# Decays of the state spread over partitions through memory, and the scan's mask written by ScalarE

## Chip, cores and metric

One core of one Trainium2 chip runs the kernel. The metric is the device time of one execution in microseconds; three runs of the kernel before gave 542.21, 542.33 and 542.66 us, median 542.33.

## What is computed

The input x has 1024 tokens of 512 features. A Mamba-2 layer with four heads of 128 features and a gated MLP (1792 hidden features) follow with residuals, then a layer norm, a second gated MLP (1376 hidden features) and another layer norm. All inputs are float32. The change lies in the scan of the Mamba layer, whose chunks have 128 tokens:

```python
dt = jax.nn.softplus(dt + dt_bias)
A = -jnp.exp(A_log)
a = (dt * A)...                        # per token and head
cs = jnp.cumsum(a, axis=-1)            # inside a chunk of 128
Ldec = jnp.where(tri, jnp.exp(cs[..., :, None] - cs[..., None, :]), 0.0)
att = jnp.einsum('bchqn,bchkn->bchqk', Cc, Bc) * Ldec
Yd = jnp.einsum('bchqk,bchkp->bchqp', att, Xdt)
dec_end = jnp.exp(cs[..., -1:] - cs)
states = jnp.einsum('bchq,bchqn,bchqp->bchpn', dec_end, Bc, Xdt)
g = jnp.exp(cs[..., -1])
S = g * S + st                         # from chunk to chunk
Yo = jnp.einsum('bchqn,bchpn,bchq->bchqp', Cc, prev, jnp.exp(cs))
Y = Yd + Yo + D * xh
```

The mask `tri`, the decay from the chunk's start `exp(cs)` and its last value `g` are what the change touches.

## The kernel before

Everything is in SBUF; each engine has its own queue of instructions, written out by hand, and semaphores order them. A queue runs strictly in the written order, so an instruction that waits holds up all behind it on its engine.

**Stages.** The tokens are two halves of four chunks. First the input is normed and transposed and the 11 tiles of the input projection are computed for half 0 (0 to 43 us: `project(0, i)`). Then comes the scan over the eight chunks (43 to 134 us), into which the tiles of half 1's projection are put: `BETWEEN` names the iteration and place of each (`fill(it, place)` on TensorE, `leave_between` on ScalarE). Behind the scan are the two MLPs (134 to 534 us). Float32 weights and activations are split in a rounded part and a rest, and each product is three matmuls (`three`, L517 to L521).

**One iteration of the scan on TensorE** (L718 to L736) is scores(it+1), a projection tile, mix(it), more tiles, out_proj(it-1), h2_t(it-2) and bx_t(it+2). In iteration 2 the projection tiles are 6, 7, 8, 9 and 10; in iterations 3 to 6 there are none.

**Decays.** Softplus runs on VectorE in 16 small steps per half (`softplus`, L1333); the semaphore `soft` counts them, 16 after half 0 and 32 after half 1. On VectorE softplus(1) stands at the end of iteration 1, behind y_rest(1), taps(1, 2), hidden(0) and taps(1, 3). GpSimd multiplies the triangle with a (`tri_times_a`, L435, tile r_hl). scores(n) (L601) writes into bank B_D the mask (L612: -1e30 where masked, times an identity) and adds two matmuls with `strict` (L615): the exponents of Ldec. Into B_E it writes two matmuls with a matrix of ones (L621): cs of each token, the same in every partition. Then the C·B products go to B_S (L625). ScalarE (`exps`, L942) makes decay from B_D, carry from B_E, and copies carry's last column (carry_last). GpSimd (`decays`, L447) makes to_end and ce = carry times C; VectorE makes att (`attention`, L1359) and updates the state with carry_last (`update_state`, L1392, L1398). mix(n) (L628) reads state, ce, att and xs.

**Banks.** The transposes of the time steps of both halves (`dt_t`, L574) go to B_D as well, so scores(2) waits until VectorE has read them (L610, released by L1328). `leave` (L906) empties the projection's banks on ScalarE (L928, L930, L933), and `split_pair` (L876, L879) rounds weights.

**The other engines in iterations 3 to 6.** ScalarE: exps(it+1), scale_x(it+1), y_hi(it), square_hid(it-1) (L892), h2_hi(it-2), bx_copy(it+2). GpSimd: tri_times_a(it+2), decays(it+1), then the rms and the residual sum of hid(it-1). VectorE: h2_norm(it-2), attention(it+1), y_gate(it), update_state(it), y_rest(it), hidden(it-1), h2_lo(it-2).

Of the kernel before, what the change touches and what calls it, by code (L numbers as in the profile page):

```python
# [69 lines left out]
def build(nc, rests, x, pairs, firsts_w, units, downs, cols, rows, ln2, out):  # L70
    ctx = ExitStack()
    with ctx:
# [19 lines left out]
        ident_r = sb("ident_r", [P, P], F32R)  # L92
        never_f = sb("never_f", [P, P])
        never = sb("never", [P, H, P], F32R)
        ones = sb("ones", [P, P], F32R)
# [17 lines left out]
        a_hl = sb("a_hl", [P, NHALF, CPH, 2, H], F32R)  # L113

        to_end = sb("to_end", [P, 2, H])
        carry_last = sb("carry_last", [P, 2, H])
# [12 lines left out]
        with ExitStack() as former:  # L129
# [11 lines left out]
            carry = attn("carry", [P, H, P])  # L141
# [27 lines left out]
        down_lo = sb("down_lo", [P, 2, DM], F32R)  # L169

# [25 lines left out]
        def x_bank(c):  # L196

            return [B_E, B_O, B_Y, B_ST][c] if c < CPH else [B_E, B_O][c % 2]

# [21 lines left out]
        def heads(b):  # L221
# [18 lines left out]
        cin_rdy, halo_rdy, tap_dve, conv_rdy, car_pre = map(  # L240
            sem, ("cin_rdy", "halo_rdy", "tap_dve", "conv_rdy", "car_pre"))
        dtt_ps, dt_sum, soft, dt_exp = map(sem, ("dtt_ps", "dt_sum", "soft", "dt_exp"))
        bxt_ps, bx_rdy = sem("bxt_ps"), sem("bx_rdy")
        r_rdy, s_ps, d_ps, e_ps, dec_exp, car_exp, end_rdy = map(
            sem, ("r_rdy", "s_ps", "d_ps", "e_ps", "dec_exp", "car_exp", "end_rdy"))
# [142 lines left out]
        def _(pool):  # L388
# [9 lines left out]
            pool.memset(state[:, :, :], 0.0).then_inc(zeroed, 1)  # L398
            pool.wait_ge(zeroed, 7)
# [35 lines left out]
            def tri_times_a(n):  # L435

                half, c = divmod(n, CPH)
                pool.wait_ge(soft, SOFT_STEPS * (half + 1))
                wait(pool, e_ps, n)
                pool.tensor_tensor(  # L440
                    r_hl[:, :, :, :].rearrange("p s h q -> p (s h) q"),
                    tri[:, :].rearrange("p (a q) -> p a q", a=1).to_broadcast([P, 2 * H, P]),
                    a_hl[:, half, c, :, :].bitcast(F32).rearrange("p s (h a) -> p (s h) a", a=1)
                        .to_broadcast([P, 2 * H, P]),
                    ALU.mult).then_inc(r_rdy, 1)

            def decays(n):  # L447
# [6 lines left out]
                pool.wait_ge(car_exp, n + 1)  # L454
                wait(pool, y_ps, n)
                pool.tensor_tensor(ce[:, :, :], carry[:, :, :],
# [59 lines left out]
        def _(pe):  # L516
# [57 lines left out]
            def dt_t(half):  # L574

                pe.wait_ge(in_free, half * IN_COUNT + 1)
                wait(pe, dec_exp, 2 * half)
                for c in range(CPH):
                    last = pe.transpose(B_D[:, c * P:c * P + 2 * H], dt_row[0:2 * H, c * P:(c + 1) * P],
# [21 lines left out]
            def scores(n):  # L601
# [273 lines left out]
        def _(act):  # L875
# [65 lines left out]

            def exps(n):  # L942
# [4 lines left out]
                act.wait_ge(e_ps, n + 1)  # L947
                wait(act, ce_rdy, n)
# [863 lines left out]
```

## Time and profile before

| | |
|---|---|
| median of three runs | 542.33 us |
| the profiled execution, whole | 542.38 us |
| its span, first to last instruction | 540.7 us |
| mean granted TensorE clock | 0.996 |
| TensorE busy | 527.1 us, 97% |
| VectorE busy | 446.3 us, 83% |
| ScalarE busy | 331.1 us, 61% |
| GpSimd busy | 90.3 us, 17% |

The profile is of one execution. PE is TensorE, PEld its weight loads, DVE VectorE, ACT ScalarE, POOL GpSimd, SPq SyncE's queue of transfers. Matmuls are pipelined, so a recorded duration (0.39 us for 512 columns) is longer than the distance to the next one (0.23); the chain of waits shows the latter. An arrow in square brackets names what ended the idle time ahead of an instruction.

### The profile page before, as it was taken

What the parts mean: (1) busy time and instruction counts of PE and PEld (TensorE: products, weight loads), DVE (VectorE), ACT (ScalarE), POOL (GpSimd) and SP (SyncE); (2) the same over time, 40 slices, a digit from 0 to 9 for tenths busy, and PEclk for the clock granted to TensorE, in tenths of its full rate; (3) what the DMA queues carried; (4) which work ended last, traced back from release to release, by engine and by line L of the source; (5) the groups of instructions that cost most, each with busy time, mean ns of one, the idle gap of its engine ahead of it and who ended that gap; (6) DMA issues with size and microseconds to landing.
All of it is one profiled execution on the core that took longest, in us unless ns stands there. A gap on an engine that the chain in (4) does not pass through costs nothing.

```text
span 540.7 us, 8831 instructions
## 1 busy us (share of the span) xinstructions
PE 527.1 (97%) x3278; PEld 462.4 (86%) x3278; DVE 446.3 (83%) x664; ACT 331.1 (61%) x522; POOL 90.3 (17%) x138
## 2 busy tenths in 40 slices
PE   7998999999999999999999999999999999999995
PEld 6885677777778999999999999999999988999983
DVE  4995879877778989879887898889978999978765
ACT  6787757654745656555667655566576665576642
POOL 5305322574300000000050000000500000140003
PEclk9999999999999999999999999999999999999998
DMA  8545522100301433222233322223333224322602
GB/s 269 172 145 195 175 79 98 61 0 1 136 21 68 167 118 113 82 84 82 110 118 116 118 80 80 82 113 118 116 118 102 84 69 158 108 61 106 213 2 78
DMA packets 14298, 56.96 MB, mean 105 GB/s; under 512 B 1840, under 2 KB 1840, under 8 KB 11184
## 3 DMA queue, kind: packets, MB, share of 16 engines
q1 hardware_dynamic: 14256, 56.40, 30.1%
q8 instruction: 26, 0.43, 0.3%
q14 instruction: 16, 0.13, 0.1%
HBM read 51.67 MB, written 4.72 MB: 104 GB/s over the span
## 4 chain that ended last, share of the span: by engine, by line
PE 91%; DVE 3%; issue 2%; DMA 1%; POOL 1%; ACT 1%; SPq 0%; POOLq 0%; DVEq 0%; ACTq 0%
PE bank L519 28%; PE bank L521 28%; PE bank L520 27%; PE bank L526 2%; PE bank L635 1%; PE bank L639 1%; PE bank L625 1%; PE bank L645 1%; DMA resid<-in_x 1%; PE bank L621 1%; DMA pair_raw<-in_pairs 1%; PE bank L615 1%; DVE xbc L1315 0%; DVE att L1368 0%; DVE bn L1652 0%
## 5 line engine op out<-in xcount | busy, mean ns | idle before, releaser
L519 PE MATMUL bank<-t_hi,pair_hi 128*128 128x256 f32 x276 | 78.1, 283 | 1.6 <-issue 0.9
L521 PE MATMUL bank<-t_hi,pair_lo 128*128 128x256 f32 x276 | 77.4, 281 | 0.0
L520 PE MATMUL bank<-t_lo,pair_hi 128*128 128x256 f32 x276 | 77.3, 280 | 0.0
L519 PE MATMUL bank<-down_hi,g_hl 128*128 128x512 f32 x196 | 76.8, 392 | 0.1
L521 PE MATMUL bank<-down_hi,g_hl 128*128 128x512 f32 x196 | 76.7, 391 | 0.0
L520 PE MATMUL bank<-down_lo,g_hl 128*128 128x512 f32 x196 | 76.6, 391 | 0.0
L519 PE MATMUL bank<-act_hi,pair_hi 128*128 128x512 f32 (+1 forms) x204 | 73.0, 358 | 0.1
L521 PE MATMUL bank<-act_hi,pair_lo 128*128 128x512 f32 (+1 forms) x204 | 69.7, 342 | 0.0
L520 PE MATMUL bank<-act_lo,pair_hi 128*128 128x512 f32 (+1 forms) x204 | 69.5, 341 | 0.0
L1029 ACT ACTIVATE down_hi<-down_raw 128x1024 fp32r<-128x1024 f32 (+1 forms) x23 | 24.0, 1042 | 70.8 <-PE bank L521 70.8
L1516 DVE TENSOR_TENSOR pair_lo<-pair_raw,pair_hi 128x1024 fp32r<-128x1024 f32 x48 | 58.4, 1218 | 0.0
L474 POOL TENSOR_SCALAR rstd<-mv 128x1 f32<-128x1 f32 x12 | 5.3, 445 | 303.4 <-DVE mv L1654 302.6
L1104 ACT ACTIVATE pair_hi<-pair_raw 128x1024 fp32r<-128x1024 f32 x48 | 50.7, 1057 | 7.1 <-PE bank L521 6.6
L519 PEld LDWEIGHTS bank<-t_hi,pair_hi 128*128 128x128 f32 x276 | 51.9, 188 | 2.5 <-issue 1.3
L520 PEld LDWEIGHTS bank<-t_lo,pair_hi 128*128 128x128 f32 x276 | 52.0, 188 | 0.0
L521 PEld LDWEIGHTS bank<-t_hi,pair_lo 128*128 128x128 f32 x276 | 52.0, 188 | 0.0
L519 PE MATMUL bank<-act_hi,raw_hi 128*128 128x256 f32 x184 | 51.6, 280 | 0.0
L521 PE MATMUL bank<-act_hi,raw_lo 128*128 128x256 f32 x184 | 51.4, 279 | 0.0
L520 PE MATMUL bank<-act_lo,raw_hi 128*128 128x256 f32 x184 | 51.3, 279 | 0.0
L1464 DVE TENSOR_TENSOR down_lo<-down_raw,down_hi 128x1024 fp32r<-128x1024 f32 (+1 forms) x23 | 27.5, 1195 | 27.9 <-ACT down_hi L1029 27.9
L519 PEld LDWEIGHTS bank<-act_hi,pair_hi 128*128 128x128 f32 x204 | 38.4, 188 | 7.1 <-issue 2.2
L520 PEld LDWEIGHTS bank<-act_lo,pair_hi 128*128 128x128 f32 x204 | 38.4, 188 | 6.2 <-issue 1.2
(201 smaller groups left out, 1329.5 us busy)
## 6 DMA issues: line engine op xcount, KB each, us to landing
raw<-in_units SPq DMA_DIRECT2D x24, 1024.0 KB, 4.7
down_raw<-in_downs SPq DMA_DIRECT2D x22, 512.0 KB, 3.3
pair_raw<-in_pairs SPq DMA_DIRECT2D x14, 512.0 KB, 4.5
pair_rests<-pair_lo SPq DMA_DIRECT2D x5, 512.0 KB, 5.1
pair_lo<-pair_rests SPq DMA_DIRECT2D x5, 512.0 KB, 3.3
resid<-in_x SPq DMA_DIRECT2D x8, 256.0 KB, 5.3
down_raw<-in_firsts_w SPq DMA_DIRECT2D x8, 256.0 KB, 3.1
out<-resid SPq DMA_DIRECT2D x8, 256.0 KB, 3.0
```

The costliest lines, as they stand in the source:

```text
L519: pe.matmul(dst, w_hi, m_hi, start=start, stop=False, skip_group_check=shared)
L520: pe.matmul(dst, w_hi, m_lo, start=False, stop=False, skip_group_check=shared)
L521: return pe.matmul(dst, w_lo, m_hi, start=False, stop=stop, skip_group_check=shared)
L526: last = pe.transpose(dst[:, k * P:(k + 1) * P], src[:, k * P:(k + 1) * P], ident[:, :])
L615: last = pe.matmul(B_D[:, :], strict[:, :], flat(r_hl[:, i, :, :]), start=False, stop=i == 1)
L621: last = pe.matmul(B_E[:, :], ones[:, :], flat(r_hl[:, i, :, :]), start=i == 0, stop=i == 1)
L625: pe.matmul(B_S[:, :], xbc[:, half, 1, tok], xbc[:, half, 2:CONV, tok], start=True, stop=True)\
L635: pe.matmul(B_Y[:, h * P:(h + 1) * P], state[:, h, :], ce[:, h, :], start=h == 0, stop=False, skip_group_check=True)
L1029: act.activation(down_of(u)[1], down_of(u)[0], ACT.Copy).then_inc(dhi, 1)
L1104: act.activation(pair_hi[:, part, :, :, :].rearrange("p j k f -> p (j k f)"), pair_raw[:, part, :, :, :].rearrange("p j k f -> p (j k f)") ...
L1464: dve.tensor_tensor(down_of(u)[2], down_of(u)[0], f32(down_of(u)[1]), ALU.subtract)\
L1516: dve.tensor_tensor(pair_lo[:, part, :, :, :].rearrange("p j k f -> p (j k f)"), pair_raw[:, part, :, :, :].rearrange("p j k f -> p (j k f)"),
```

## The change

L612's matmul goes: ScalarE copies the mask from `never_f` into B_D ahead of the scores, and the scores' two matmuls add to it. So that TensorE adds in place of overwriting, one matmul writes B_D once with start, after projection tile 3 of half 0. The two matmuls of L621 go: once per half, TensorE computes cs for the four chunks and four heads at once as 16 partitions of 128 columns (`running_sums`), ScalarE takes the exponential and sends it to memory (`decays_from_start`), and for each chunk but the first it loads it back into all 128 partitions (`load_carry`). `carry` has two buffers, and its last column is read in place. ce(0) isn't computed, and the state of chunk 0 is copied. The transposed steps of half 1 go to B_E.

The core of the diff (signatures, renamed views, semaphores and buffers left out):

```diff
@@ gpsimd
-            pool.memset(state[:, :, :], 0.0).then_inc(zeroed, 1)
             def tri_times_a(n):
-                wait(pool, e_ps, n)
+                wait(pool, d_ps, n)
             def decays(n):
...
                     .then_inc(end_rdy, 1)
-                pool.wait_ge(car_exp, n + 1)
+                if n == 0:
+                    return
+                pool.wait_ge(carry_in[n % 2], 16 * ((n + 1) // 2))
+                pool.wait_ge(conv_rdy, (half + 1) * CONV)
                 wait(pool, y_ps, n)
@@ tensor
             def dt_t(half):
                 pe.wait_ge(in_free, half * IN_COUNT + 1)
-                wait(pe, dec_exp, 2 * half)
+                if half:
+                    pe.wait_ge(from_start_rdy, 1)
...
             def scores(n):
-                wait(pe, dec_exp, n)
                 if n == 0:
-                    pe.wait_ge(dt_sum, 2)
-                    pe.wait_ge(ones_rdy, 4)
+                    pe.wait_ge(ones_rdy, 2)
                     pe.wait_ge(xn_rdy, NCH)
-                if n == 2:
-                    pe.wait_ge(dt_sum, 5)
-                pe.matmul(B_D[:, :], ident_r[:, :], flat(never[:, :, :]), start=True, stop=False)
+                pe.wait_ge(mask_rdy, n + 1)
                 pe.wait_ge(r_rdy, n + 1)
                 for i in range(2):
-                    last = pe.matmul(B_D[:, :], strict[:, :], flat(r_hl[:, i, :, :]), start=False, stop=i == 1)
+                    last = pe.matmul(B_D[:, :], strict[:, :], flat(r_hl[:, i, :, :]), start=False, stop=i == 1,
+                                     skip_group_check=True)
                 last.then_inc(d_ps, 1)
-                if n == 0:
-                    pe.wait_ge(xt_lo, NCH)
-                wait(pe, car_exp, n)
-                for i in range(2):
-                    last = pe.matmul(B_E[:, :], ones[:, :], flat(r_hl[:, i, :, :]), start=i == 0, stop=i == 1)
-                last.then_inc(e_ps, 1)
...
+            def running_sums(half):
+                pe.wait_ge(soft, SOFT_STEPS * (half + 1))
+                if half == 0:
+                    pe.wait_ge(xt_lo, NCH)
+                else:
+                    pe.wait_ge(dt_sum, 5)
+                for i in range(2):
+                    last = pe.matmul(B_E[0:CPH * H, 0:P], a_hl[:, half, i, :, :].rearrange("p c h -> p (c h)"), tri_r[:, :], start=i == 0, stop=i == 1)
+                last.then_inc(sums_ps, 1)
             def mix(n):
-                    pe.wait_ge(ce_rdy, n + 1)
+                    pe.wait_ge(ce_rdy, n)
...
+                if i == 3:
+                    pe.wait_ge(ones_rdy, 2)
+                    pe.wait_ge(dt_sum, 2)
+                    pe.matmul(B_D[:, :], tri_r[:, :], act_hi[:, 0, 0, :], start=True, stop=True).then_inc(bank_set, 1)
...
             scores(0)
-            pe.wait_ge(xt_lo, NCH)
+            running_sums(0)
...
                 if it + 1 < NCH:
                     scores(it + 1)
+                if it == 2:
+                    running_sums(1)
                 fill(it, 0)
@@ scalar
+            def mask(n):
+                if n == 0:
+                    act.wait_ge(masks, 4)
+                    act.wait_ge(bank_set, 1)
+                else:
+                    act.wait_ge(dec_exp, n)
+                act.activation(heads(B_D), never_f[:, :].rearrange("p (a q) -> p a q", a=1).to_broadcast([P, H, P]),
+                               ACT.Copy).then_inc(mask_rdy, 1)
+            def decays_from_start(half):
+                act.wait_ge(sums_ps, half + 1)
+                wait(act, scratch_in, 16 * half)
+                act.activation(from_start[:, :], B_E[0:CPH * H, 0:P], ACT.Exp).then_inc(from_start_rdy, 1)
+                act.wait_ge(from_start_rdy, half + 1)
+                act.dma_start(scratch[half].rearrange("c (h q) -> (c h) q", h=H), from_start[:, :]).then_inc(scratch_in, 16)
+            def load_carry(n):
+                half, c = divmod(n, CPH)
+                act.wait_ge(scratch_in, 16 * (half + 1))
+                wait(act, ce_rdy, n - 2)
+                wait(act, st_rdy, n - 1)
+                act.dma_start(carry[:, n % 2, :, :].rearrange("p h q -> p (h q)"),
+                              scratch[half, c:c + 1].to_broadcast([P, H * P])).then_inc(carry_in[n % 2], 16)
             def exps(n):
...
                 act.activation(decay[:, :, :], heads(B_D), ACT.Exp).then_inc(dec_exp, 1)
-                act.wait_ge(e_ps, n + 1)
-                wait(act, ce_rdy, n)
-                act.activation(carry[:, :, :], heads(B_E), ACT.Exp).then_inc(car_pre, 1)
-                act.wait_ge(car_pre, n + 1)
-                wait(act, st_rdy, n - 1)
-                act.activation(carry_last[:, n % 2, :], carry[:, :, P - 1], ACT.Copy).then_inc(car_exp, 1)
+                if n + 1 < NCH:
+                    mask(n + 1)
...
+                if i == 4:
+                    mask(0)
...
             leave_between(-1, 4)
+            decays_from_start(0)
             scale_x(0)
             bx_copy(1)
+            load_carry(1)
             for it in range(NCH):
                 if it + 1 < NCH:
                     exps(it + 1)
+                if it == 2:
+                    decays_from_start(1)
                 leave_between(it, 0)
...
                     bx_copy(it + 2)
+                    load_carry(it + 2)
@@ vector
             def update_state(n):
                 dve.wait_ge(st_ps, n + 1)
-                dve.wait_ge(car_exp, n + 1)
-                wait(dve, st_rdy, n)
+                if n == 0:
+                    dve.tensor_copy(state[:, :, :], heads(B_ST)).then_inc(st_rdy, 1)
+                    return
+                dve.wait_ge(carry_in[n % 2], 16 * ((n + 1) // 2))
+                dve.wait_ge(st_rdy, n)
...
-                                                    scalar=carry_last[:, n % 2, h:h + 1],
+                                                    scalar=carry[:, n % 2, h, P - 1:P],
...
             dve.tensor_copy(strict[:, :], strict_f[:, :]).then_inc(ones_rdy, 1)
-            dve.tensor_copy(ident_r[:, :], ident[:, :]).then_inc(ones_rdy, 1)
-            dve.tensor_scalar(ones[:, :], strict_f[:, :], 0.0, 1.0, ALU.mult, ALU.add).then_inc(ones_rdy, 1)
-            dve.tensor_copy(never[:, :, :], never_f[:, :].rearrange("p (a q) -> p a q", a=1)
-                            .to_broadcast([P, H, P])).then_inc(ones_rdy, 1)
+            dve.tensor_copy(tri_r[:, :], tri[:, :]).then_inc(ones_rdy, 1)
```

## Rows read from the trace of the kernel before

**Rows 1.** The page, share of busy time, TensorE.

```profile
PE 527.1 (97%) x3278; PEld 462.4 (86%) x3278; DVE 446.3 (83%) x664; ACT 331.1 (61%) x522; POOL 90.3 (17%) x138
```

**Rows 2.** The chain of waits, chunk 7's scores: start us, us, what.

```profile
122.70 0.23 PE bank L612
122.93 0.47 PE bank L615 x2
123.40 0.46 PE bank L621 x2
123.86 0.86 PE bank L625 x2
```

**Rows 3.** The timeline, 46 to 50 us: start us, us, engine, line, instruction.

```profile
46.19 1.06 ACT L879 ACTIVATE pair_hi<-pair_raw 128x1024 fp32r<-128x1024 f32 x1 [1.51 <-DMA pair_raw<-in_pairs]
...
49.33 0.59 ACT L949 ACTIVATE carry<-bank 128x512 f32<-128x512 f32 x1
...
49.49 0.50 PE L612 MATMUL bank<-never,ident_r 128*128 128x512 f32 x1 [1.41 <-ACT decay L946]
```

**Rows 4.** The timelines of TensorE and ScalarE, 60 to 62 us.

```profile
60.45 0.47 PE L612 MATMUL bank<-never,ident_r 128*128 128x512 f32 x1 [0.58 <-DVE dv L1328]
...
60.55 0.22 ACT L940 ACTIVATE dv<-dv 128x16 f32<-128x16 f32 x1 [3.20 <-DVE dv L1330]
...
61.39 0.77 ACT L930 ACTIVATE xbc<-bank,cols_b 128x512 f32<-128x512 f32 x1
```

**Rows 5.** The timelines of VectorE and TensorE, 73 to 84 us.

```profile
73.89 0.69 DVE L1389 TENSOR_TENSOR y_hl<-y,y_hl 128x512 fp32r<-128x512 f32 x1 [2.62 <-ACT y_hl L974]
...
77.34 2.32 DVE L1315 SCALAR_TENSOR_TENSOR xbc<-cin,cols_b,xbc 128x512 f32<-128x512 f32 x3
...
83.90 0.17 DVE L1356 TENSOR_TENSOR a_hl<-a_c,a_hl 128x16 fp32r<-128x16 f32 x1
...
77.58 1.02 PE L625 MATMUL bank<-xbc 128*128 128x512 f32 x2
```

**Rows 6.** Busy time and granted clock in stretches; below, TensorE's timeline, 5 to 9 us.

```profile
48.00:49.40 1.40, 0.08 (x1) 0.00 (x0) 0.00 (x0) 1.39 (x3) 0.00 (x0) 1.00 0.57 108
...
534.00:534.50 0.50, 0.13 (x1) 0.00 (x0) 0.47 (x3) 0.22 (x1) 0.38 (x2) 1.00 0.00 0
...
536.00:536.50 0.50, 0.00 (x0) 0.00 (x0) 0.50 (x1) 0.32 (x2) 0.26 (x1) 0.57 1.01 385
...
5.50 1.06 PE L694 MATMUL bank<-ident 128*128 128x128 f32 x4
...
8.11 0.66 PE L526 MATMUL bank<-ident,normed 128*128 128x128 f32 x4 [0.45 <-DVE normed L1297]
```

**Rows 7.** The timeline, 92 to 127 us.

```profile
92.26 0.60 ACT L933 ACTIVATE zs<-bank 128x512 f32<-128x512 f32 x1 [0.24 <-PE bank L521]
...
114.39 0.48 PE L612 MATMUL bank<-never,ident_r 128*128 128x512 f32 x1
...
117.18 0.63 ACT L892 ACTIVATE junk<-hid 128x512 bf16<-128x512 f32 x1 [1.36 <-DVE hid L1408]
...
122.45 0.48 PE L612 MATMUL bank<-never,ident_r 128*128 128x512 f32 x1
...
123.46 1.11 DVE L1398 SCALAR_TENSOR_TENSOR state<-state,carry_last,bank 128x128 f32<-128x128 f32 x4
...
124.71 1.13 PE L635 MATMUL bank<-ce,state 128*128 128x128 f32 x8
...
126.24 0.63 ACT L892 ACTIVATE junk<-hid 128x512 bf16<-128x512 f32 x1 [1.36 <-DVE hid L1408]
```

**Rows 8.** Transfers: tile, issuer, count, size, us from issue to landing.

```profile
ln_b<-in_ln SPq DMA_DIRECT2D x1, 256.0 KB, 5.0
```

**Rows 9.** The timelines of VectorE and GpSimd, 50 to 52 us.

```profile
50.68 1.39 DVE L1375 TENSOR_TENSOR att<-att,dskip_diag 128x512 f32<-128x512 f32 x1
...
50.24 1.28 POOL L456 TENSOR_TENSOR ce<-carry,xbc 128x512 f32<-128x512 f32 x1 [0.53 <-ACT carry_last L952]
```

More of the change, by code:

```diff
@@ L67, with build @@
 ATANH = [1.0 / (2 * n + 1) for n in range(8)]
-def build(nc, rests, x, pairs, firsts_w, units, downs, cols, rows, ln2, out):
+def build(nc, rests, scratch, x, pairs, firsts_w, units, downs, cols, rows, ln2, out):
     ctx = ExitStack()
@@ L91, in build @@
         strict = sb("strict", [P, P], F32R)
-        ident_r = sb("ident_r", [P, P], F32R)
+        tri_r = sb("tri_r", [P, P], F32R)
         never_f = sb("never_f", [P, P])
-        never = sb("never", [P, H, P], F32R)
-        ones = sb("ones", [P, P], F32R)
+        from_start = sb("from_start", [CPH * H, P])
         ln_b = sb("ln_b", [P, DM])
@@ L140, in build @@
             decay = attn("decay", [P, H, P])
-            carry = attn("carry", [P, H, P])
+            carry = attn("carry", [P, 2, H, P])
             ce = attn("ce", [P, H, P])
@@ L169, in build @@
         down_lo = sb("down_lo", [P, 2, DM], F32R)
+        sb("space", [P, H * P])
         g1_hl = sb("g1_hl", [P, 2, 2, HT], F32R)
@@ L198, in x_bank, with steps_bank @@
             return [B_E, B_O, B_Y, B_ST][c] if c < CPH else [B_E, B_O][c % 2]
+        def steps_bank(half):
+            return B_E if half else B_D
         def h2_bank(n):
@@ L438, in tri_times_a @@
                 pool.wait_ge(soft, SOFT_STEPS * (half + 1))
-                wait(pool, e_ps, n)
+                wait(pool, d_ps, n)
                 pool.tensor_tensor(
[L441 to L444, printed above, removed]
+                    r_hl[:, :, :, :],
+                    tri[:, :].rearrange("p (a b q) -> p a b q", a=1, b=1).to_broadcast([P, 2, H, P]),
+                    a_hl[:, half, :, c, :].bitcast(F32).rearrange("p s (h a) -> p s h a", a=1)
+                        .to_broadcast([P, 2, H, P]),
                     ALU.mult).then_inc(r_rdy, 1)
@@ L576, in dt_t @@
                 pe.wait_ge(in_free, half * IN_COUNT + 1)
-                wait(pe, dec_exp, 2 * half)
+                if half:
+                    pe.wait_ge(from_start_rdy, 1)
                 for c in range(CPH):
-                    last = pe.transpose(B_D[:, c * P:c * P + 2 * H], dt_row[0:2 * H, c * P:(c + 1) * P],
+                    last = pe.transpose(steps_bank(half)[:, c * P:c * P + 2 * H], dt_row[0:2 * H, c * P:(c + 1) * P],
                                         ident[0:2 * H, 0:2 * H])
@@ L1325, in dt_bias_sum @@
                 v, e = dv[:, 0, :, :], dv[:, 1, :, :]
-                dve.tensor_tensor(v, heads(B_D)[:, :, 0:H], per_head(dtb_b[:, :]), ALU.add).then_inc(dt_sum, 1)
+                steps = heads(steps_bank(half))
+                dve.tensor_tensor(v, steps[:, :, 0:H], per_head(dtb_b[:, :]), ALU.add).then_inc(dt_sum, 1)
                 dve.wait_ge(dt_sum, 3 * half + 1)
-                dve.tensor_tensor(v, heads(B_D)[:, :, H:2 * H], v, ALU.add).then_inc(dt_sum, 1)
+                dve.tensor_tensor(v, steps[:, :, H:2 * H], v, ALU.add).then_inc(dt_sum, 1)
                 dve.wait_ge(dt_sum, 3 * half + 2)
@@ L1354, in softplus @@
                 step(dve.tensor_tensor(a, dt, per_head(neg_a[:, :]), ALU.mult))
-                step(dve.tensor_copy(a_hl[:, half, :, 0, :], a))
-                step(dve.tensor_tensor(a_hl[:, half, :, 1, :], a, f32(a_hl[:, half, :, 0, :]), ALU.subtract))
+                step(dve.tensor_copy(a_hl[:, half, 0, :, :], a))
+                step(dve.tensor_tensor(a_hl[:, half, 1, :, :], a, f32(a_hl[:, half, 0, :, :]), ALU.subtract))
                 assert done[0] == SOFT_STEPS * (half + 1)
@@ L1808 @@
     rests = nc.dram_tensor("pair_rests", (IN_PAIRS, P, 2, KT, P), F32, kind="Internal").ap()
-    build(nc, rests, *args, out)
+    scratch = nc.dram_tensor("decays_of_state", (NHALF, CPH, H * P), F32, kind="Internal").ap()
+    build(nc, rests, scratch, *args, out)
     result = run_bass_kernel_spmd(nc, [arrays], core_ids=[0])
```

24 lines of the change are left out of this document (12 added, 12 removed).

## The prediction, as it was put on record before the changed kernel was timed

> **What bounds the kernel now.** I read the shares of the engines first. The reader sees TensorE busy for 97% of the span [rows 1]; whatever takes matmuls off it, or makes it wait, moves the end unless a wait elsewhere swallows it. In the chain of waits I then looked at the scan, from 43 to 134 us. For one chunk TensorE pays 0.23 us for the mask (L612), 0.47 for the two of L615, 0.46 for the two of L621, and 0.86 for the two of L625 [rows 2]. The change removes L612 and L621: 0.23 + 0.46 = 0.70 us a chunk after rounding, 5.6 us for eight chunks, if every one is worth its length. So I read the timeline around each chunk for what TensorE would meet earlier, and the queues' order for what it must newly wait for.
>
> **Start of the scan, chunks 0 to 2.** One new matmul of 512 columns stands after tile 3 of the first half (it sets B_D): +0.23 by the pitch of L612 [rows 2]. The first fixed point comes at 49.49: there TensorE had waited 1.41 us for ScalarE's exponential of chunk 0, and ScalarE had itself been late because a transfer landed only at 46.19 [rows 3]. That transfer is issued behind the end of a projection, so it moves with the 0.23. ScalarE now writes the next mask between that exponential and the scores of chunk 1. No row shows ScalarE writing 512 columns into a bank; the nearest is its exponential out of one, 0.59 [rows 3]. I take 0.6 (bounds 0.4 and 0.9). Then chunk 1's two matmuls start some 0.6 us after chunk 0's exponential, where before 0.23 of L612 stood, and L621 is gone: +0.23 +0.6 -0.70 is about zero. Chunks 0 and 1 together bring nothing (bounds -0.5 and +0.4). In chunk 2 TensorE waited 0.58 us for L1328, since the steps of the second half lay in the scores' bank; they move to B_E, so that wait goes, and so do 0.70 us of matmuls. But a stall that goes shows what is late next: project(1, 3), behind these scores, writes the bank that ScalarE empties at L930, ending at 61.39 + 0.77 = 62.16, and ScalarE is held by L940, which waits for VectorE [rows 4]. TensorE reached project(1, 3) at 60.45 + 0.23 + 0.47 + 0.46 + 0.86 = 62.5, and would now at 61.2. So only about 0.4 is gained by that. VectorE's own chain before it gets shorter by a little: its addition beside GpSimd's product for chunk 0 ended after 1.39 us, while GpSimd's product took 1.28 [rows 9], and that product, never used for chunk 0, is dropped. I take -0.5 for chunks 0 to 2 (bounds -1.3 and +0.2).
>
> **The new wait, the largest term.** running_sums(1) is put into TensorE's queue straight after scores(3), and it waits for all 32 steps of softplus, that is for the second half. Before, only GpSimd's r_hl(4) waited for these, and its reader, scores(4), stands a whole iteration further down the queue. TensorE ends scores(3) at 77.58 + 0.87 = 78.4, but L1356, the last step, ends at 83.90 + 0.17 = 84.07 [rows 5]. VectorE works from 73.89 to there without a gap (y_rest, a convolution, hidden(0), another convolution, then softplus) [rows 5], so it can't come much sooner. It begins when ScalarE has y, which follows project(1, 4), so the chain moves with the -0.5. TensorE arrives at 78.4 - 0.5 - 0.7 (chunk 3) = 77.2; softplus is done at 83.6, with the signal 83.7. **Stall: +6.4** (bounds 5.2, if VectorE meets less of GpSimd, and 7.2). Behind it in TensorE's queue is the rest of its work; ScalarE, waiting for the sums in decays_from_start(1), holds up only leave(1, 6), which needs TensorE anyway. The two small matmuls of 128 columns with a filled and drained array: +0.25 (bounds 0.1 and the 0.47 of L615). The first half's pair costs the same but lies ahead of the 1.41 us in which TensorE waits anyway [rows 3].
>
> **TensorE's clock.** At the end of the trace TensorE's last matmul ends at 534.13; the mean granted clock of 536.0 to 536.5 is 0.57, so it fell to its lower level (1.2 GHz) at about 536.07, 1.9 us later. In the idle 1.4 us of 48.0 to 49.4 it had stayed at 1.00 [rows 6]. A stall of 6.4 us is over three times that 1.9. What a slow stretch costs, the start shows: the column reads 1.00 there, but four transposes took 1.06 at 5.50, and 0.66 at 8.11 [rows 6]; the first figure is that of the half pace, and so they run at half pace until about 6.5, from 1.60 on, 5 us. Half of 5 us is lost: **+2.5** (bounds 0, as at 48 us, and 3.5, when the slow stretch is 7 us). The Trainium skill, TensorE: Matmul & The Clock Gate, part 1, has the array's clock halved after an idle stretch and full again only later. By that rule the stretch behind this stall is slow, and the term stands; by the column of granted clock at the start alone it would be zero, and the sum 547.6.
>
> **Chunks 4 to 7.** Gross, -4 x 0.70 = -2.8. But TensorE's pace there is 8.06 us a chunk (L612 at 114.39 and 122.45), and the loop over the other engines runs at 9.06: L892 at 117.18 and 126.24 [rows 7]. That loop is hid -> square -> GpSimd's rms, sum, r_hl, to_end -> ScalarE's xs and y_hi -> VectorE's y_rest -> hid, and the change leaves every member of it. At chunk 6 it has used up the slack: update_state ends at 123.46 + 1.11 = 124.57, mix(6) starts at 124.71 [rows 7]. The loop hangs on TensorE at L933 (92.26, idle before it ended by TensorE) [rows 7], behind the stall, so it moves with the stall and not with chunks 4 to 6. After mix(6) nothing is removed from TensorE any more. So TensorE runs into mix(5) and mix(6) early and waits: I take -0.2 of the -2.8 (bounds -2.8, if the loop shortens as much, and +0.5).
>
> **The transfers and ScalarE.** Each chunk ScalarE loses an exponential and a copy and gains a mask and one issue of a transfer; by [rows 3] these are level, and after chunk 3 it has idle time before xs. The nearest transfer is ln_b, 256 KB repeated over partitions, 5.0 us to landing [rows 8]. load_carry is issued one to two iterations, 8 to 16 us, ahead of the mix that reads it, so I cost it at nothing; its cover is that distance. For chunk 1 ScalarE waits for the small write to memory first; a wait of up to the 5.0 us of ln_b delays the exponential of chunk 1, which VectorE reads only after the rests of two output weights. At the full 5 us, up to 1 us comes on top, before the softplus, and is in the upper end.
>
> **Sum**, against the profiled execution's own time, 542.38 (span 540.7 and 1.7 around it; 0.05 above the median of the runs, so no correction): -0.5 -0.7 +6.4 +0.25 +2.5 -0.2 = +7.75: **550.1 us**.
>
> **Rivals.**
> 1. The stall comes but the clock holds, or comes back at once. For it: 1.4 us of idleness left it at 1.00. Against: the fall at 536.07. +5.25: 547.6. Chance 0.14.
> 2. The loop gives way, because chunks 4 to 7 leave GpSimd and VectorE fewer collisions or it had slack that I don't see; the -2.8 is kept with clock loss: 547.5. Chance 0.13. (Both 1 and 2: 545.0, inside these chances.)
> 3. The transfers are late: each carry lands after its product is due, and GpSimd, in order, delays the loop by about 1 us in each of three chunks: 553. For it, 5.0 us of ln_b; against, the distance. Chance 0.06.
> 4. Faster: the softplus is covered. One mechanism: VectorE would have to finish it by the 77.2 at which TensorE arrives, 6.4 us earlier than I place it. Then stall and clock loss are away: -0.5 -0.7 +0.25 -0.2 = -1.15, 541.2, or 538.6 with the -2.8. Against it is VectorE's unbroken work from 73.89. Chance 0.04.
> My case (stall, slow clock, loop holding) has 0.63.
>
> **How the numbers follow.** My case alone spans 548.3 to 552.3 by the bounds of the stall and clock. The range 546.5 to 552.8 takes in rivals 1 and 2 and leaves out 4, most of 3 and the pair of 1 and 2. Above or below 0.2% (1.1 us, about what can be told here): only rival 4 is faster, 0.04; 0.01 for within, 0.95 slower.
>
> **What would show it.** In the changed profile: TensorE idle about 6 us before the running sums' second matmul, released by VectorE's last softplus step; granted clock near 0.5 for some us behind it; no L612/L621; no wait for L1328 in chunk 2, but one for ScalarE's emptied bank; short waits of TensorE before mix(5) and mix(6), released by the state update; pace of 9 us between squares as before; ce never released late by a transfer. Wrong if the idle time before these sums is under 4 us, if the clock stays up, or if the chunks after it come at 7.4 us each.

## The result, and the profile after

The changed kernel takes 549.96 us (median of four runs, 549.04 to 552.03), the kernel before 542.27 us (four runs, 541.49 to 542.66). The ratio is 1.0149, interval 1.0117 to 1.0181: slower by about 7.7 us. The profiled execution took 549.41 us, span 547.7, against 542.38 and 540.7 before: 7.0 us of span to explain. TensorE's line on the page and the granted clock in 40 slices:

```profile
PE 524.7 (96%) x3259; PEld 459.4 (84%) x3259; DVE 444.7 (81%) x659; ACT 330.7 (60%) x516; POOL 86.8 (16%) x136
...
PEclk9998997999999999999999999999999999999999
```

TensorE is busy for 2.4 us less than in [rows 1], yet the span is longer: the time lies in waits and in the clock (slices of 13.7 us; the 8 is the fourth, 41 to 55 us, the 7 the seventh, 82 to 96 us). The list of TensorE's waits (total, times, longest) names them:

```profile
PE bank L637 <- DVE a_hl L1405: 6.2, 1, 6.2
PE bank L621 <- ACT bank L968: 2.0, 1, 2.0
...
PE bank L647 <- DVE state L1450: 1.2, 2, 0.6
...
PE bank L527 <- ACT xbc L949: 0.7, 1, 0.7
```

L637 is running_sums, L621 scores (L615 before), L647 mix (L635 before), L527 to L529 a projection. The timeline around the first wait, chunk 0's exponential onward:

```profile
49.20 0.60 ACT L991 ACTIVATE decay<-bank 128x512 f32<-128x512 f32 x1
49.83 0.60 ACT L968 ACTIVATE bank<-never_f 128x512 f32<-128x512 f32 x1
...
50.48 0.93 PE L621 MATMUL bank<-r_hl,strict 128*128 128x512 f32 x2 [2.04 <-ACT bank L968]
...
51.12 0.35 ACTq L976 DMA_DIRECT2D decays_of_state<-from_start  x1
...
52.72 0.35 ACTq L984 DMA_DIRECT2D carry<-decays_of_state  x1
...
56.43 0.41 PE L588 MATMUL bank<-ident,dt_row 8*128 8x8 f32 x4
```

Between chunk 0's exponential and TensorE's next matmul the mask (0.60 us) now lies on the path. The idle time is 2.04 us where it was 1.41 [rows 3]. Granted clock in stretches (the column before the last two; the first pair is TensorE's busy time):

```profile
50.00:50.50 0.50, 0.02 (x1) 0.02 (x1) 0.50 (x3) 0.50 (x2) 0.07 (x1) 1.00 0.92 328
50.50:51.00 0.50, 0.50 (x2) 0.28 (x2) 0.50 (x2) 0.50 (x2) 0.00 (x0) 0.84 1.02 377
51.00:54.00 3.00, 3.00 (x6) 1.65 (x6) 2.97 (x4) 2.42 (x8) 2.07 (x2) 0.50 0.37 139
54.00:54.50 0.50, 0.50 (x3) 0.37 (x2) 0.50 (x2) 0.42 (x1) 0.10 (x1) 0.75 0.56 193
81.50:82.00 0.50, 0.00 (x0) 0.00 (x0) 0.50 (x1) 0.00 (x0) 0.50 (x1) 0.56 0.01 4
82.00:85.00 3.00, 0.00 (x0) 0.00 (x0) 2.59 (x13) 0.00 (x0) 0.54 (x1) 0.50 0.00 0
85.00:88.25 3.25, 2.90 (x9) 2.32 (x10) 3.15 (x4) 0.27 (x1) 2.50 (x2) 0.50 0.03 8
88.25:88.50 0.25, 0.25 (x2) 0.24 (x1) 0.25 (x1) 0.00 (x0) 0.00 (x0) 0.73 0.00 0
```

The clock fell twice: at about 50.84, with TensorE already at work again, until about 54.25; and at about 81.56, inside the large stall, until about 88.38. So 3.4 us of work in the first stretch and 3.0 in the second ran at 1.2 GHz. The large stall itself:

```profile
78.14 1.02 PE L626 MATMUL bank<-xbc 128*128 128x512 f32 x2
...
85.12 0.17 DVE L1405 TENSOR_TENSOR a_hl<-a_c,a_hl 128x16 fp32r<-128x16 f32 x1
...
85.35 0.40 PE L637 MATMUL bank<-tri_r,a_hl 128*16 128x128 f32 x2 [6.19 <-DVE a_hl L1405]
85.55 0.74 PE L527 MATMUL bank<-act_hi,pair_hi 128*128 128x512 f32 x1
...
86.08 0.63 PE L528 MATMUL bank<-act_lo,pair_hi 128*128 128x512 f32 x1
86.51 0.63 PE L529 MATMUL bank<-act_hi,pair_lo 128*128 128x512 f32 x1
...
89.68 1.05 PE L647 MATMUL bank<-ce,state 128*128 128x128 f32 x8
```

project(1, 6), 85.55 to 89.68, takes 4.13 us; while the clock is low a matmul of it starts 0.43 us after the one before (86.08 to 86.51). Then the chunks after it:

```profile
108.12 1.05 PE L647 MATMUL bank<-ce,state 128*128 128x128 f32 x8
...
115.71 1.05 PE L647 MATMUL bank<-ce,state 128*128 128x128 f32 x8
...
116.33 0.63 ACT L911 ACTIVATE junk<-hid 128x512 bf16<-128x512 f32 x1 [1.60 <-DVE hid L1460]
...
123.85 1.13 PE L647 MATMUL bank<-ce,state 128*128 128x128 f32 x8 [0.61 <-DVE state L1450]
...
125.37 0.63 ACT L911 ACTIVATE junk<-hid 128x512 bf16<-128x512 f32 x1 [1.36 <-DVE hid L1460]
...
132.89 1.13 PE L647 MATMUL bank<-ce,state 128*128 128x128 f32 x8 [0.62 <-DVE state L1450]
```

Before, the mixes stood here (the last, 124.71, is in [rows 7]); the first line is dt_t(1), which is 56.43 after:

```profile
54.59 0.41 PE L579 MATMUL bank<-ident,dt_row 8*128 8x8 f32 x4
...
81.17 1.05 PE L635 MATMUL bank<-ce,state 128*128 128x128 f32 x8
...
100.40 1.05 PE L635 MATMUL bank<-ce,state 128*128 128x128 f32 x8
...
108.44 1.05 PE L635 MATMUL bank<-ce,state 128*128 128x128 f32 x8
...
116.50 1.05 PE L635 MATMUL bank<-ce,state 128*128 128x128 f32 x8
```

After minus before: dt_t(1) +1.84; mix(2) +8.51; mix(3) +7.72; mix(4) +7.27; mix(5) +7.35; mix(6) +8.18. TensorE gains 0.8 and 0.45 in two chunks, and gives it back in waits for the state update (0.61 and 0.62) and in one of 0.58 for GpSimd's r_hl ahead of the last scores, while the squares of hid keep their pace: 9.04 us apart (116.33 to 125.37), 9.06 in [rows 7]. The last matmul is 6.99 us late (541.12 for 534.13).

The 1.2 us between +8.2 and +7.0 fall in the two MLPs, whose code is the same. The first and the last of ScalarE's 52 instructions there that write sg, a part of the gate, are, after and then before:

```profile
152.25 0.60 ACT L1171 ACTIVATE sg<-bank 128x512 f32<-128x512 f32 x1
...
533.99 0.42 ACT L1108 ACTIVATE sg<-sg 128x256 f32<-128x256 f32 x1 [1.71 <-DVE sg L1586]
```

```profile
144.01 0.60 ACT L1130 ACTIVATE sg<-bank 128x512 f32<-128x512 f32 x1
...
527.01 0.42 ACT L1067 ACTIVATE sg<-sg 128x256 f32<-128x256 f32 x1 [1.71 <-DVE sg L1534]
```

So the lag goes from 8.24 to 6.98 us, a little at a time (it is 8.6 at 244 us and 7.6 at 368).

The transfers, which were the point of the change (size, median us to landing):

```profile
carry<-decays_of_state ACTq DMA_DIRECT2D x7, 256.0 KB, 3.3
...
decays_of_state<-from_start ACTq DMA_DIRECT2D x2, 8.0 KB, 2.0
```

No instruction waited for either of them in this execution.

### The profile page after: what moved, and what is told of

Read it like the earlier page. It is cut to its first block, busy times and chain, and to the rows that moved or that the text cites. A ratio compares the mean times of both kernels' runs of the same rounds, so it can differ in the third digit from the quotient of the medians.

```text
span 547.7 us, 8792 instructions
## 1 busy us (share of the span) xinstructions
PE 524.7 (96%) x3259; PEld 459.4 (84%) x3259; DVE 444.7 (81%) x659; ACT 330.7 (60%) x516; POOL 86.8 (16%) x136
## 4 chain that ended last, share of the span: by engine, by line
PE 84%; DVE 6%; ACT 4%; issue 3%; DMA 2%; POOL 1%; SPq 0%; ACTq 0%; POOLq 0%; DVEq 0%
PE bank L527 27%; PE bank L529 26%; PE bank L528 26%; PE bank L534 1%; DVE xbc L1363 1%; DMA pair_raw<-in_pairs 1%; DMA resid<-in_x 1%; PE bank L647 1%; PE bank L651 1%; ACT pair_hi L898 1%; DVE normed L1468 0%; PE bank L657 0%; POOL r_hl L444 0%; ACT xbc L949 0%; DVE att L1417 0%
## 5 line engine op out<-in xcount | busy, mean ns | idle before, releaser
L527 PE MATMUL bank<-t_hi,pair_hi 128*128 128x256 f32 x276 | 78.1, 283 | 1.3 <-issue 0.9
L529 PE MATMUL bank<-t_hi,pair_lo 128*128 128x256 f32 x276 | 77.2, 280 | 0.0
L527 PE MATMUL bank<-down_hi,g_hl 128*128 128x512 f32 x196 | 76.8, 392 | 0.1
L529 PE MATMUL bank<-down_hi,g_hl 128*128 128x512 f32 x196 | 76.4, 390 | 0.0
L527 PE MATMUL bank<-act_hi,pair_hi 128*128 128x512 f32 (+1 forms) x204 | 73.7, 361 | 0.8 <-ACT xbc L949 0.7
L529 PE MATMUL bank<-act_hi,pair_lo 128*128 128x512 f32 (+1 forms) x204 | 70.4, 345 | 0.0
L527 PEld LDWEIGHTS bank<-t_hi,pair_hi 128*128 128x128 f32 x276 | 52.0, 188 | 2.3 <-issue 1.3
L529 PEld LDWEIGHTS bank<-t_hi,pair_lo 128*128 128x128 f32 x276 | 52.0, 188 | 0.0
L527 PE MATMUL bank<-act_hi,raw_hi 128*128 128x256 f32 x184 | 51.4, 279 | 0.0
L529 PE MATMUL bank<-act_hi,raw_lo 128*128 128x256 f32 x184 | 51.2, 279 | 0.0
L527 PEld LDWEIGHTS bank<-act_hi,pair_hi 128*128 128x128 f32 x204 | 39.2, 192 | 8.3 <-issue 3.1
```

The lines of the kernel that those rows point to most:

```text
L527: pe.matmul(dst, w_hi, m_hi, start=start, stop=False, skip_group_check=shared)
L529: return pe.matmul(dst, w_lo, m_hi, start=False, stop=stop, skip_group_check=shared)
```

## The experiments

My theory at the start: four things cost the time, (a) the stall of running_sums(1), (b) the slow clock behind it, (c) a longer first wait with a slow clock of its own, (d) a loop of the other engines that swallows what TensorE saves in chunks 4 to 6. The rivals were that the transfers or the plain order of the queues cost it, or that the clock column shows no real slowness. Every kernel was timed beside the kernel before on one chip: k1 to k4 share a chip, k5 to k8 a second and k9 to k11 a third. Across chips the ratios are the fairer comparison.

**k1_sums_late** (the changed kernel, sums of the second half later):

```
                 if it + 1 < NCH:
                     scores(it + 1)
-                if it == 2:
-                    running_sums(1)
                 fill(it, 0)
...
                 mix(it)
                 fill(it, 1)
+                if it == 2:
+                    running_sums(1)
```

On ScalarE decays_from_start(1) moves likewise, behind scale_x(3).

> The changed kernel, with the sums of the second half later in two queues and nothing else: on TensorE running_sums(1) stands behind the tile that follows mix(2), on ScalarE decays_from_start(1) behind scale_x(3). Theory (the wait for softplus, and the slow clock behind it, are most of the loss): TensorE's idle 6.2 us before the sums is under 0.3 us, the granted clock stays at 1.00 from 75 us on, and the project(1, 6) behind scores(3) takes 2.8 us instead of 4.1; 6.2 + 1.4 = 7.6 us go, 549.4 - 7.6 = 541.8, or up to 542.8 because the loop of the other engines keeps chunks 4 to 6 at 9 us (waits before mix(5) and mix(6) of 0.5 to 1 us as in the changed kernel, or more). Rival (the transfers or ScalarE's longer queue would hold the scan anyway, and the wait for softplus only hides that): a wait of the same size turns up behind it, at ce or at the emptied banks, and the time stays above 547.

Measured: 544.77 us, ratio 1.0040 (1.0026 to 1.0054). Its waits of TensorE:

```profile
PE bank L621 <- ACT bank L968: 2.0, 1, 2.0
...
PE bank L657 <- DVE act_lo L1352: 1.5, 1, 1.5
```

The stall is gone, and the granted clock is 1.00 from 75 us on. That returned 5.2 us by the medians, not the 7.6 that (a) and (b) weigh together: behind a stall that goes the next late thing stands, here chunk 3's state product (L657), whose bank is free only once VectorE has taken the rounding rest of a transposed h2 from it (L1352), and smaller things. The place of the sums is the main cause; the time is 2 us above even the upper figure expected. The first wait is still there, and so is its slow clock: the mean granted clock of k1's twelve executions is 0.990 to 0.994, that of the kernel before beside them 0.996 to 0.999 in 22 of 23 executions (0.991 in the other, of 545.87 us).

**k2_start** (the changed kernel, only the start of the scan): the rounding of the sixth weight pair, which waits for a transfer [rows 3], goes behind chunk 0's exponential and the mask.

```
-                if i and i % 2 == 0:
+                if i and i % 2 == 0 and (half or i < IN_COUNT - 1):
                     split_pair(0, half * IN_PAIRS + i // 2 + 1)
...
             exps(0)
+            split_pair(0, IN_PAIRS + 1)
```

> The changed kernel, with one thing moved on ScalarE: the rounding of weight pair 6, which waits for its transfer until 46.5 us, comes behind the exponential of chunk 0 and the next mask instead of ahead of the copy for chunk 0. Theory (the first idle time of TensorE, 2.0 us before scores(1), lets the clock fall at 50.8 for 3.4 us): no idle time there over 0.5 us, clock 1.00 from 48 to 60 us; 2.0 + 1.7 = 3.7 us less until 56 us. The wait for softplus stays, between 5.5 and 6.5 us, since VectorE's work before it hangs on the same tiles. In all 3 to 3.7 us less: 545.7 to 546.4. Rival (VectorE's own queue from 51 to 62 us is the bound there, so the early gain is taken back before scores(3)): the start is better, but softplus ends at most 1 us earlier than 85.3, and the whole stays above 548.

Measured: 548.58 us, 1.0107 (1.0084 to 1.0130). A miss: only 1.4 us came back. The first wait is gone and the clock stays at 1.00 from 48 to 60 us. But ScalarE's timeline shows what stood hidden beside that wait:

```profile
49.73 0.35 ACTq L976 DMA_DIRECT2D decays_of_state<-from_start  x1
...
54.29 0.35 ACTq L984 DMA_DIRECT2D carry<-decays_of_state  x1
...
54.76 0.60 ACT L991 ACTIVATE decay<-bank 128x512 f32<-128x512 f32 x1 [3.03 <-DMA decays_of_state<-from_start]
...
57.56 0.47 PE L527 MATMUL bank<-act_hi,pair_hi 128*128 128x512 f32 x1 [2.63 <-ACT xbc L949]
```

The 8 KB written to memory land about 4.5 us after the issue, and load_carry(1), ahead of chunk 1's exponential in ScalarE's order, makes all of ScalarE wait 3.03 us; TensorE pays 2.63 for it. This is the wait that the prediction named for chunk 1 and priced at up to 1 us. In the changed kernel the issue comes 1.4 us later (51.12), load_carry(1) follows at 52.72, and the landing was not waited for at all. In k1, whose start is the changed kernel's, ScalarE waited 0.91 us for it: its absence in one execution was partly chance.

**k3_both** (both edits). 

> Both edits at once. Theory: they add up, and what then bounds chunks 4 to 7 is the loop of GpSimd, ScalarE and VectorE at 9.05 us a chunk: 541.8 - 3 = 538.8 at best, 539.8 with the loop; TensorE waits in sum 1.5 to 3 us before mix(4) to mix(6) and scores(7). Rival (the loop gives way when TensorE is early): no wait of TensorE in 100 to 135 us, squares of hid (L911) 7.4 us apart, 538.

Measured: 543.90 us, 1.0017 (0.9996 to 1.0038), 4 us above what was expected: k2's wait (here 2.5 us in two pieces, the longer 1.6) and k1's waits are both there. No sure difference to before. The executions differ: the five quickest (541.07 to 543.43 us) have a mean granted clock of 0.996 to 0.998, the other seven (543.81 to 545.55) of 0.991 to 0.994.

**k4_busy** (the changed kernel, idle time filled with work that leaves no result: 14 transposes of the identity ahead of scores(1), and 50 before the sums, behind a wait that the sums have anyway, for the bank to be read).

```
+            keep_busy(B_O, 14)
             for it in range(NCH):
...
                 if it == 2:
+                    pe.wait_ge(dt_sum, 5)
+                    keep_busy(B_E, 50)
                     running_sums(1)
```

> The changed kernel, with TensorE given work that nobody reads in its two idle times: 14 transposes of the identity into B_O before the scan's first iteration (1.5 of the 2.0 us), and 50 into B_E ahead of running_sums(1) (5.5 of the 6.2 us). Every wait and the order of all else stay. Theory (the slow matmuls behind both idle times come from the granted clock, and that from the idleness): clock 1.00 throughout 48 to 90 us, project(1, 1) and project(1, 6) take 2.8 us each; 1.7 + 1.4 = 3.1 us less, 546.3, with the softplus wait itself still there (the sums at about 83.6 us instead of 85.35). Rival (the pace behind the waits is slow because of weights or operands not there yet, whatever the clock says): both tiles take 4 us as before, and the time is 549.4 or, if the transposes delay something, more.

Measured: 548.19 us, 1.0105 (1.0077 to 1.0133), runs from 546.59 to 550.78, where 546.3 was expected; the profiled one is 546.59, 2.8 under the changed kernel's. The stretch that holds both stalls:

```profile
48.00:90.00 42.00, 40.22 (x204) 30.45 (x204) 34.56 (x68) 26.18 (x59) 14.89 (x13) 1.00 0.42 138
```

```profile
83.67 0.44 PE L527 MATMUL bank<-act_hi,pair_hi 128*128 128x512 f32 x1
...
86.47 1.05 PE L647 MATMUL bank<-ce,state 128*128 128x128 f32 x8
```

The clock stays up, and project(1, 6) takes 2.80 us instead of 4.13: the slow clock behind the stall costs 1.33 us. The running sums start at 83.54 instead of 85.35, 1.8 us earlier. That comes from the start: scores(1) begins at 50.30, 0.18 us earlier, and dt_t(1) at 54.74, 1.69 us earlier, so 1.5 us between them are the clock's. So (b) and (c) are real, 1.3 us and about 1.5 us in the profile; the medians are 1.8 us apart with scattered runs and overlapping intervals, and agree only in direction.

**k5_pool** (k3 and an edit on GpSimd: to_end(it + 1), a member of the loop, is taken out of decays and put ahead of the product r_hl(it + 2) in its queue; ce stays behind) and **k6_before_pool** (the same edit on the kernel before):

```
+            to_ends(0)
             decays(0)
             for it in range(NCH + 1):
+                if it + 1 < NCH:
+                    to_ends(it + 1)
                 if it + 2 < NCH:
                     tri_times_a(it + 2)
```

> k3_both with one edit on GpSimd: in each iteration to_end(it + 1) comes ahead of the r_hl product for chunk it + 2 instead of behind it; ce(it + 1) stays behind. Theory (in k3_both TensorE stands still for 3.3 of the 40 us from 100 on because of the loop hid, square, rms, sum, r_hl, to_end, xs, y_hi, y_rest, hid): the 2.3 us of r_hl leave the loop, the squares of hid come 7.4 to 7.7 us apart instead of 9.05, TensorE's idle time from 100 to 140 falls under 1.5 us, and the whole by about 2 us: 541.5 by the profiled run. Rival (the waits there come from VectorE's own work, 30.8 of 40 us and in a fixed order, or from the banks): less than 0.7 us goes, 543 or more.

> The kernel before with the same edit on GpSimd and nothing of the change. Theory (before the change the loop has just used up its slack at chunk 6, 0.14 us before mix(6)): nothing is to be had, 542.3 within 0.3 us, though the squares come closer together than 9.05 us. Rival (the loop cost the kernel before as well): 541.5 or less.

Measured: k5 541.81 us, 0.9981 (0.9970 to 0.9991); k6 541.63 us, 0.9989 (0.9972 to 1.0005). The squares of hid in k5 come at 109.87, 118.64 and 127.40: 8.77 us a chunk for 9.04; in k6 it is 8.75. The loop is thus real, but GpSimd's order is only 0.3 us of it; 7.4 to 7.7 us a chunk were expected. Before the change the shorter loop brings nothing sure: TensorE hardly waits for it there. After it, k5 is 2.1 us under k3, and k9, further down, 1.8 us under k10 on the same chip; each pair differs in this edit alone. Most of that is not the loop: the wait of 1.5 us ahead of L657 is in the traces of k3 and k10 and not in those of k5 and k9. From mix(3) to mix(4) k10 takes 9.09 us and k9 7.61; from there to mix(6) it is 17.11 and 17.26. k5 still has ScalarE waiting 3.53 us for the small write, and TensorE 3.1.

**k7_before_start** and **k8_before_both** (k2's edit on the kernel before, alone and with the GpSimd edit): how much do the two rearrangements bring without the change?

> The kernel before with the rounding of weight pair 6 behind the exponentials of chunk 0, as in k2_start. Theory: TensorE's 1.4 us of idle time at 48 us goes, but as in k2_start it then waits for the bank that ScalarE empties (L930) behind project(1, 1), 1 to 2.5 us, since the late rounding puts leave(1, 1) later: 541.9, within 0.6 us of the kernel before. Rival (that idle time was on the path with its full length): 540.9.

> The kernel before with both of these edits. Theory: whatever k7_before_start gains early is kept through the chunks now, since the loop no longer meets TensorE there: k7_before_start less 0.3 us, 541.5. Rival: as k7_before_start or slower, because the products of r_hl then fall on VectorE's additions of two operands.

Measured: 539.91 us, 0.9958 (0.9946 to 0.9970), and 539.69 us, 0.9951 (0.9938 to 0.9964). Both figures were missed, by 2.0 and 1.8 us. k7 brought more than the 1.41 us wait that it removes. In its profiled execution (540.65 us, the slowest of five) the scan ends 1.77 us earlier than before: of the 0.58 us ahead of chunk 2's scores [rows 4] only 0.17 are left, and the wait expected at L930's bank did not come. The rest of the difference between the medians has no known cause.

**k9_late_load** (k5, and load_carry(1) issued one step later), **k10_late_load_only** (the same without the GpSimd edit), **k11_load_after_start** (k2 with it, sums in their old place):

```
             bx_copy(1)
-            load_carry(1)
             for it in range(NCH):
...
                 if it == 0:
+                    load_carry(1)
                     dt_exps(1)
```

> k5_pool with load_carry(1) behind scale_x(1) in iteration 0 instead of ahead of the exponential of chunk 1. In k5_pool ScalarE stood 3.5 us in its queue until the small write had landed, 5.0 us after its issue, and TensorE then stood 3.1 us for the bank that ScalarE empties. Theory: both waits go; TensorE idle under 1 us from 50 to 60, clock 1.00 from 60 to 76 (0.92 in k5_pool); 3.1 us and some 0.7 of clock less than k5_pool's 541.8: 538.3, below the 539.7 of k8_before_both. Rival (ce(1) or the state update then waits for the load, and the wait only moves to mix(1)): TensorE waits at mix(1) for 1 to 3 us and the time stays within 1 us of 541.8.

> k3_both (GpSimd's order as in the changed kernel) with the later load_carry(1). Theory: TensorE gets to iteration 2 some 2.5 us earlier, and the loop, which hangs on it, takes about as much time after that: 543.9 - 2.5 = 541.4, with TensorE's idle time of 3 us from 100 to 140 still there; so the edit on GpSimd alone (k9 against this) is worth 2 to 3 us. Rival (k5_pool's gain came from elsewhere): within 1 us of k9_late_load.

> k2_start with the later load_carry(1), everything else as in the changed kernel, the early sums too. Theory (what k2_start lacked of the 3.7 us was ScalarE's wait for the small write): the 2.6 us wait for the emptied bank goes, TensorE reaches the sums 2 to 2.5 us earlier and softplus ends as much earlier: 548.6 - 2.4 = 546.2; the wait for softplus stays at 6 us. Rival (the early gain is taken back by VectorE in any case): 548 or more.

Measured: k9 537.94 us, 0.9915 (0.9901 to 0.9930); k10 539.74 us, 0.9945 (0.9930 to 0.9959); k11 544.91 us, 1.0046 (1.0029 to 1.0062). k9 came as expected; k10 is 1.7 us and k11 1.3 us quicker than expected. k9 against k5 is 3.9 us for moving one issue of a transfer, k11 against k2 3.7 and k10 against k3 4.2 (3.6, 3.3 and 3.9 by the ratios), so the exposed wait for the small write is worth more than the 2.04 us of idleness that k2 took away. In k9 the clock is 1.00 over both stretches:

```profile
48.00:90.00 42.00, 41.70 (x176) 30.11 (x177) 37.16 (x70) 29.82 (x65) 13.52 (x12) 1.00 0.46 157
100.00:140.00 40.00, 38.32 (x177) 28.24 (x176) 30.35 (x60) 20.49 (x47) 23.26 (x25) 1.00 0.18 59
```

TensorE stands idle for 0.3 us of the 42, and for 1.7 us of the 40 from 100 us on, where the loop holds it:

```profile
113.56 0.63 ACT L918 ACTIVATE junk<-hid 128x512 bf16<-128x512 f32 x1 [1.60 <-DVE hid L1468]
...
122.34 0.63 ACT L918 ACTIVATE junk<-hid 128x512 bf16<-128x512 f32 x1 [1.60 <-DVE hid L1468]
```

k11 also has the large stall (6.2 us) and the slow stretch behind it. k10 differs from it in the place of the sums alone and takes 5.2 us less, on the same chip: the second measurement of what that place costs.

k9 is faster than the kernel before by 0.85%. Against k8, which has the same two rearrangements without the change, it is 1.75 us faster by the medians and 2.0 by the ratios (0.9915 and 0.9951, each against the kernel before on its own chip). Not all of that is the idea of the change at work in the scan. Counted from the kernel before, the first sg comes 3.91 us early in k9 and 3.23 in k8, so 0.7 us is won by the end of the scan; the last sg comes 5.02 and 3.22 early, so another 1.1 us is won in the MLPs. There the same thing happens with every kernel that has the change, and with none that lacks it. How much later each comes than in the kernel before, at the first and last sg, in us:

```
kernel                       first sg   last sg
changed kernel                 8.24       6.98
k1                             3.08       2.07
k2                             7.09       5.82
k3                             1.21       0.98
k4                             4.98       3.88
k5                             1.14       0.19
k9                            -3.91      -5.02
k10                           -2.26      -2.74
k11                            4.79       4.45
k6 (without the change)       -0.85      -0.84
k7 (without the change)       -1.77      -1.78
k8 (without the change)       -3.23      -3.22
```

## Why the prediction was right or wrong, step by step

All in the profiled executions, us:

```
term                                        predicted   measured
chunks 0 to 2, at the end of softplus         -0.5        +1.2
the stall of the running sums                  6.4         6.2
  sums ready, after scores(3) ended before    +5.2        +6.9
the sums' own matmuls                         +0.25       +0.2
slow clock behind the stall                   +2.5        +1.3
chunks 4 to 6 (loop holds)                    -0.2        -0.3
the two MLPs (feed-forward layers)             0          -1.2
```

6.9 is 85.35 less the 78.44 (77.58 + 0.86) at which scores(3) ended before; with 0.2 and 1.3 it makes mix(2)'s +8.5 within rounding, and the layers bring it to 7.0.

**The stall: right, in place, cause and size.** 6.2 us, released by the last step of softplus, as written. k1 shows that it goes when only the sums' place changes.

**Chunks 0 to 2: wrong, and the step is "Chunks 0 and 1 together bring nothing".** The mask was priced rightly at 0.6 us, and the sum of starts gave about zero at full clock: scores(1) would have ended about 0.3 later than before. What I left out is that the same 0.6 us lengthens TensorE's idle time from 1.41 to 2.04 us, and that the clock fell after that one. dt_t(1) came 1.84 us late, so some 1.5 us are the clock's; k4, with the idle time filled, holds the clock at 1.00 there and has dt_t(1) 1.69 us earlier. I had read the 1.00 at 1.41 us of idleness [rows 6] as saying that this stretch is safe, and put no price on what the change adds to it, in the sum or in the bounds. The later waits of the second chunk came as predicted (L1328's gone, 0.7 us for the emptied bank in place of it), but on top of a start that was 1.8 us late. The whole term ended at +1.2, outside its bounds of -1.3 to +0.2.

**The clock behind the stall: mechanism right, size off.** It fell 2.4 us after TensorE's last matmul ended (79.16 to 81.56), where I had 1.9 from the end of the kernel, and came back 3.0 us after it resumed. I took 5 us of slow work from the start of the kernel; it was 3.0, and half of about 3 is what is lost (1.33 by k4). The Trainium skill, TensorE: Matmul & The Clock Gate, Part 1, gives 426.7 ns from one matmul of 512 columns to the next at the low clock and 215.7 at the high one; the trace agrees at the low clock, with 0.43 us (86.08 to 86.51), and shows a little more at the high one, 0.23 (88.75 to 88.98 in the same projection), which is the figure used here.

**Chunks 4 to 7: right.** The waits before mix(5) and mix(6), 0.61 and 0.62, are the ones forecast, released by the state update; the 0.58 us for r_hl ahead of scores(7) was not named. k5 and k6 show the loop by shortening it.

**The transfers: right for the changed kernel, in part by luck.** "up to 1 us" for chunk 1's wait was too low: exposed, it costs 1.6 (k3) to 3.1 us (k5) of TensorE and, by k11 against k2, 3.7 us of time. In the profiled execution the write was issued 1.4 us later than in k2 and landed by 52.72, 1.6 us after its issue, just as ScalarE came to it; chunk 1's exponential started at 53.19 without idle time ahead of it. In k1, with the same start, it took 2.4 us (51.65 to 54.09) and ScalarE waited.

**The MLPs: put at nothing, and -1.2 us.** This is no scatter from one execution to the next, as the table of the first and last sg shows: it comes with the change, and its code there didn't change. The change adds, drops and enlarges tiles, so others may lie at other addresses, and the queues hold other numbers of instructions ahead of the MLPs; neither was tried, and the cause stays open.

**The bounds.** "548.3 to 552.3" for my own case doesn't follow from the bounds it names: a stall of 5.2 to 7.2 and a clock term of 0 to 3.5 give 546.4 to 551.9.

So the total (550.1 forecast, 549.96 measured, 549.41 in the profiled execution) owes its closeness to luck, to errors of opposite sign: +1.7 us at the start, -1.2 in the clock, -1.2 in the layers. Of the rivals, "the clock holds" is refuted by the 0.50 of 82 to 88 us and by project(1, 6), 4.13 us with it and 2.80 in k4 without, "the loop gives way" by the squares at 9.04 us, and "the transfers are late" by the lack of any wait for them; covering the softplus did not happen.

## What to carry to other kernels

When a value is moved to a resource that several parts share (one product for four chunks, here), look for where its reader stands in an in-order queue: the place of one pair of small matmuls cost 5 us, and moving it later returned that. A wait that grew by 0.6 us came with a delay of 1.84 us here, 1.5 of it from TensorE's clock: a range must hold that case wherever a change adds idle time to TensorE. A wait that one execution doesn't show may still be there: price it as if nothing covered it, because the first repair (k2) can uncover it. And where two kernels differ by 1 or 2 us, look where in the trace the difference arises: more than half of what k9 has over k8 arises in code that the change doesn't touch.

## What was unexpected of the hardware

The clock can fall behind a wait and not in it. After 2.04 us of idleness (48.44 to 50.48) it was still 1.00 and fell 0.36 us after TensorE had resumed; in k1, behind the same 2.04 us (until 51.01), it fell at about 50.64, ahead of that (0.66 over 50 to 52 us). In k5 it fell 1.1 us after TensorE resumed at 58.01 from a wait of 3.14 us, with TensorE fully busy:

```profile
58.00:59.00 1.00, 0.99 (x4) 0.84 (x5) 1.00 (x2) 1.00 (x4) 0.69 (x1) 1.00 0.00 0
59.00:60.00 1.00, 1.00 (x4) 0.79 (x3) 1.00 (x1) 0.02 (x1) 0.63 (x1) 0.57 0.00 0
```

And the length of the wait alone does not decide: in k2, behind a wait of 2.63 us that ended at 57.56, the clock read 1.00 from 57 to 64 us, while the changed kernel's fell after 2.04. What sets it apart was not tried. So "1.41 us is safe and 2.04 is not" is no rule from these runs; what they show is that filling the wait kept the clock up.

The same write of 8 KB from 16 partitions to memory did not land in a fixed time: 2.0 us in the changed kernel (median of two), 3.4 in k2 and 3.2 in k5. The first one kept ScalarE waiting until 54.29 in k2, 4.5 us after its issue, and until 54.74 in k5, 5.1 us after it. Loads of 512 KB that SP had issued may have to do with it, but weren't tried by themselves: one was issued at 48.33, 1.4 us ahead of k2's write, and one at 48.30, 2.8 us ahead of the changed kernel's, and in k2 two more loads followed at 51.73, in the changed kernel only at 54.07. The Trainium skill, DMA: Bandwidth & Descriptors, Anatomy of one DMA, puts a fixed cost of about 2.0 us, mostly for completion, on a transfer issued by way of GpSimd. The one here is issued by ScalarE; the changed kernel's median is the same 2.0, the 4.5 us in k2 are more.
